# The last retention unit's chain placed ahead of other work, and expert scatters that do not wait for each other

## What was changed

In the retention stage the last unit's values, sums, mean, centering and squares are moved into the slot of its retention, the rest of its group norm, gate and output product go ahead of the router logits of the unit before it, and the choice, places and marks of the routing groups 2 and 3 go behind the last unit's statistics. The last unit gets an own SBUF buffer (`sc[0]`) and own PSUM places for this. In the final experts a scatter no longer waits for the one before it; what waits is the copy into its own index buffer. Tiles of odd number send the rows without a token to a second spare row, NTOK + 1, through a new table `row_odd`.

```diff
+        row_odd = sb("row_odd", [SLOT, max_tiles(*MOE[2]) + AHEAD], I32)
...
+                if self.r == 2:
+                    dve.wait_ge(self.listed, 1)
+                    dve.scalar_tensor_tensor(row_odd[:, 0:T1], row_of[:, 0:T1], float(NTOK), row_of[:, 0:T1], ALU.is_ge, ALU.add).then_inc(self.listed, 1)
...
                 hold(pool, x_in[1 - u], gathered * 16)
-                    pool.tensor_copy(row_put[u][:, :], row_of[:, ds(t, 1)])
+                    if stored is not None:
+                        hold(pool, y_out[u], stored * 16)
+                    pool.tensor_copy(row_put[u][:, :], (row_of, row_odd)[u][:, ds(t, 1)])
                     pool.tensor_copy(row_next[1 - u][:, :], row_of[:, ds(t + AHEAD + 1, 1)]).then_inc(rows_copied, 1)
 
                 def prepare_put(t, u):
-                    pool.tensor_copy(row_put[u][:, :], row_of[:, ds(t, 1)]).then_inc(rows_copied, 1)
+                    hold(pool, y_out[u], last * 16)
+                    pool.tensor_copy(row_put[u][:, :], (row_of, row_odd)[u][:, ds(t, 1)]).then_inc(rows_copied, 1)
...
-                def store_rows(t, u, index, earlier=None):
+                def store_rows(t, u, index):
                     hold(pool, y_made, t + 1)
-                    if earlier is not None:
-                        hold(pool, y_out[1 - u], earlier * 16)
                     pool.indirect_dma_start(out, bass.IndirectOffsetOnAxis(index, 0), yo[u][:, :], None).then_inc(y_out[u], 16)
 
+                hold(pool, route.listed, 2)
...
                         next_rows(t, u, row_next[u][:, 0:1])
-                        store_rows(t - 1, 1 - u, row_put[1 - u][:, 0:1], i)
-                        prepare(t, u, i + 2 + u)
+                        store_rows(t - 1, 1 - u, row_put[1 - u][:, 0:1])
+                        prepare(t, u, i + 2 + u, i)
                         scale(t, u)
...
+            og_all = lambda u: sc[0 if u == last else 1][:, 0:3 * CW]
+            sq_all = lambda u: sc[0 if u == last else 1][:, 3 * CW:6 * CW]
...
+            stat_at = lambda u: ps[:, QK, 480:480 + NG] if u == last else ps[:, Y, 0:NG]
+            out_at = lambda u: ps[0:TR, QK, 0:CT * D].rearrange("p (t n) -> p t n", t=CT) if u == last else y_at
...
 TensorE, order in a slot:
+                    if t == last:
+                        group_var(t)
                     if real(p):
                         turn(2, p, H[:, rows_of(p), :], normed[3])
-                    if real(t):
+                    if real(t) and t < last:
                         group_mean(t)
...
+                    if t == last:
+                        project_out(t, f)
                     if real(p):
                         route_logits(p)
...
                     if real(b):
                         values(b, 1)
-                        if real(f):
-                            scores(b, 2)
+                        scores(b, 2)
+                        if b == last:
+                            values(b, 2)
                         gates(b)
-                    if real(t):
+                        if b == last:
+                            group_mean(b)
+                    if real(t) and t < last:
                         project_out(t, f)
...
 ScalarE, order in a slot:
+                    if b == last:
+                        take_values(b)
                     if real(b):
                         silu(b)
...
+                    if b == last:
+                        squares(b)
                     if real(t):
                         apply(3, t, H[:, rows_of(t), :], R[t % 3])
...
 VectorE, order in a slot:
+                    if t == last:
+                        group_squares(t)
+                        guard(t)
+                        gate_values(t)
+                        take_logits(p)
+                        rank_values(RANKED_WITH[p])
+                        add_out(t)
+                        measure(3, t, R[t % 3])
+                        dve.wait_ge(logits_taken, t)
+                        route.choose(dve, ch, 3)
+                        route.place(dve, ch, 2)
+                        route.mark_slots(dve, 2)
+                        rank_values(3)
+                        route.place(dve, ch, 3)
+                        route.mark_slots(dve, 3)
+                        continue
...
+                    if b == last:
+                        weigh(b, 1)
                     if real(t):
                         gate_values(t)
...
-                    if real(b):
+                    if real(b) and b < last:
                         weigh(b, 1)
...
-                    if real(b) and real(f):
+                    if real(b):
                         weigh(b, 2)
...
+                    if b == last:
+                        group_sums(b)
+                        center(b)
                     if real(t):
                         add_out(t)
                         measure(3, t, R[t % 3])
```

More of the change, by code:

```diff
@@ L1506, in _, with prepare @@
                 last = before_last(pool)
-                def prepare(t, u, gathered):
+                def prepare(t, u, gathered, stored=None):
                     hold(pool, x_in[1 - u], gathered * 16)
-                    pool.tensor_copy(row_put[u][:, :], row_of[:, ds(t, 1)])
+                    if stored is not None:
+                        hold(pool, y_out[u], stored * 16)
+                    pool.tensor_copy(row_put[u][:, :], (row_of, row_odd)[u][:, ds(t, 1)])
                     pool.tensor_copy(row_next[1 - u][:, :], row_of[:, ds(t + AHEAD + 1, 1)]).then_inc(rows_copied, 1)
                 def prepare_put(t, u):
-                    pool.tensor_copy(row_put[u][:, :], row_of[:, ds(t, 1)]).then_inc(rows_copied, 1)
+                    hold(pool, y_out[u], last * 16)
+                    pool.tensor_copy(row_put[u][:, :], (row_of, row_odd)[u][:, ds(t, 1)]).then_inc(rows_copied, 1)
                 def next_rows(t, u, index):
@@ L1549, in _ @@
                         next_rows(t, u, row_next[u][:, 0:1])
-                        store_rows(t - 1, 1 - u, row_put[1 - u][:, 0:1], i)
-                        prepare(t, u, i + 2 + u)
+                        store_rows(t - 1, 1 - u, row_put[1 - u][:, 0:1])
+                        prepare(t, u, i + 2 + u, i)
                         scale(t, u)
                 hold(pool, rows_copied, last * 2 + 1)
-                store_rows(last * 2 - 1, 1, row_put[1][:, 0:1], last)
+                store_rows(last * 2 - 1, 1, row_put[1][:, 0:1])
                 for u in range(2):
@@ L1558, in _ @@
                     hold(pool, rows_copied, last * 2 + u + 2)
-                    store_rows(last * 2 + u, u, row_put[u][:, 0:1], last + u)
+                    store_rows(last * 2 + u, u, row_put[u][:, 0:1])
                 for u in range(2):
@@ L2048, in ffn_and_retention @@
             hidden = sc[0]
-            og_all, sq_all = sc[1][:, 0:3 * CW], sc[1][:, 3 * CW:6 * CW]
-            og = og_all.rearrange("p (g n) -> p g n", g=3)
-            og4 = og_all.rearrange("p (g b n) -> p g b n", g=3, n=L)
+            og_all = lambda u: sc[0 if u == last else 1][:, 0:3 * CW]
+            sq_all = lambda u: sc[0 if u == last else 1][:, 3 * CW:6 * CW]
+            og = lambda u: og_all(u).rearrange("p (g n) -> p g n", g=3)
+            og4 = lambda u: og_all(u).rearrange("p (g b n) -> p g b n", g=3, n=L)
             by_image = lambda x: bc(x.rearrange("p (g b) -> p g b", g=3).unsqueeze(3), [128, 3, CB, L])
@@ L2235, in group_mean @@
                     pe.wait_ge(sums_made, u + 1)
-                    if u > 0:
+                    if u == 0:
+                        pe.wait_ge(mlp_added, 2)
+                    elif u < last:
                         pe.wait_ge(o_added, u)
-                    else:
-                        pe.wait_ge(mlp_added, 2)
-                    pe.matmul(y_stat, tab["head_mean"][:, :], gstat[0], start=True, stop=True).then_inc(mean_ps, 1)
+                    pe.matmul(stat_at(u), tab["head_mean"][:, :], gstat[0], start=True, stop=True).then_inc(mean_ps, 1)
                 def group_var(u):
                     pe.wait_ge(sq_made, u + 1)
-                    if u > 0:
+                    if 0 < u < last:
                         pe.wait_ge(logits_taken, u)
-                    if u - 1 in RANKED_WITH:
+                    if u < last and u - 1 in RANKED_WITH:
                         pe.wait_ge(route.rank_taken, RANKED_WITH[u - 1] + 1)
-                    pe.matmul(y_stat, tab["head_mean"][:, :], gstat[1], start=True, stop=True).then_inc(var_ps, 1)
+                    pe.matmul(stat_at(u), tab["head_mean"][:, :], gstat[1], start=True, stop=True).then_inc(var_ps, 1)
                 def project_out(u, f):
@@ L2255, in project_out @@
                         for k in range(3):
-                            mm = pe.matmul(y_at[:, j, :], og[:, k, j * TR:(j + 1) * TR], tab["wo3"][:, k, :],
```

(57 more changed lines are left out.)

1 line of the change is left out of this document (removed).

## The computation

```python
# token mixer of the last layer (x: images x tokens x 192)
Q = (x @ Wq).reshape(B, T, H, DQK)
K = (x @ Wk).reshape(B, T, H, DQK)
V = (x @ Wv).reshape(B, T, H, DV)
Q = _xpos(Q, 1.0)
K = _xpos(K, -1.0)
scores = jnp.einsum('bihd,bjhd->bhij', Q, K) * DQK ** (-0.5)
scores = scores * _decay_mask(T)[None]
out = jnp.einsum('bhij,bjhv->bihv', scores, V)
...
mean = jnp.mean(g, axis=(2, 3), keepdims=True)      # of one head, over 64 channels and the tokens
var = jnp.var(g, axis=(2, 3), keepdims=True)
g = (g - mean) / jnp.sqrt(var + 1e-05)
...
gate = jax.nn.silu(x @ Wg)
return normed * gate @ Wo

# experts of the last layer
p = jnp.max(probs, axis=-1)
e_idx = jnp.argmax(probs, axis=-1)
...
    h = jax.nn.relu(x @ Wi_e) @ Wo_e
    return (acc + w_e[:, None] * h, None)

# the last two sums and norms
h = _layernorm(h + _L3_attn_ref(h, ...), axis=-1)
h = _layernorm(h + _L3_ffn_ref(h, ...), axis=-1)
```

## The kernel as it stood

| | |
|---|---|
| median of 3 runs | 1112.8 us (1111.37 to 1114.66) |
| the profiled execution's own time | 1107.79 us |
| its span in the profile | 1106.0 us |
| mean granted TensorE clock | 0.912 |
| PE busy | 929.1 us (84%) |
| DVE / ACT / POOL busy | 432.6 / 400.8 / 367.9 us |
| final experts' tiles begin (first gather issued) | 989.14 us |
| last scatter issued | 1097.01 us |

### Its profile

One profiled execution on the slowest core, in us unless ns is written; L12 is line 12 of the kernel. 1 busy time (PEld: TensorE's weight loads), 2 busy tenths in 40 slices (PEclk: granted clock), 3 DMA queues, 4 the chain that ended last, 5 costly groups with the idle time before them and its releaser, 6 DMA issues. The chain is left out here.

```text
span 1106.0 us, 25100 instructions
## 1 busy us (share of the span) xinstructions
PE 929.1 (84%) x8723; PEld 823.7 (74%) x8723; DVE 432.6 (39%) x1283; ACT 400.8 (36%) x1027; POOL 367.9 (33%) x594
## 2 busy tenths in 40 slices
PE   7973999999999469999973998889999999539983
PEld 6963888888898368888863997767777777429873
DVE  3665011111110234455445111346777866562222
ACT  1221444444443144556631442324443442113331
POOL 0436111111111353334111221245655543214653
PEclk9975999999999777999975999989999999759998
DMA  8743788888788350000003796000000000018882
GB/s 252 194 108 94 259 273 264 272 274 279 266 276 268 93 192 22 18 24 18 8 8 91 251 287 205 9 7 6 12 12 12 12 7 7 6 42 276 267 254 93
DMA packets 60237, 147.04 MB, mean 133 GB/s; under 512 B 15354, under 2 KB 35718, under 8 KB 54856
## 3 DMA queue, kind: packets, MB, share of 16 engines
q1 hardware_dynamic: 52504, 132.61, 37.6%
q0 software_dynamic: 6912, 13.06, 4.2%
q10 hardware_dynamic: 752, 0.43, 0.1%
HBM read 129.87 MB, written 16.20 MB: 132 GB/s over the span
## 5 line engine op out<-in xcount | busy, mean ns | idle before, releaser
L1098 PE MATMUL ps<-hid,wB 128*128 128x128 f32 x1216 | 146.2, 279 | 10.4 <-ACT hid L1151 10.4
L1098 PEld LDWEIGHTS ps<-hid,wB 128*128 128x128 f32 x1216 | 140.6, 194 | 16.0 <-ACT hid L1151 15.7
L1010 PE MATMUL ps<-xT,wA 128*128 128x128 f32 x712 | 95.7, 283 | 0.5 <-ACT xT L1144 0.5
L1010 PEld LDWEIGHTS ps<-xT,wA 128*128 128x128 f32 x712 | 91.3, 199 | 1.0 <-ACT xT L1144 0.9
L656 POOL COPY row_next<-row_of 128x1 int32 x50 | 9.1, 182 | 224.6 <-PE ps L1004 224.6
L1157 ACT ACTIVATE hid<-ps,bias 128x128 f32<-128x128 f32 x152 | 43.4, 369 | 100.6 <-PE ps L1098 100.6
L421 POOL DMA_INDIRECT xin<-h_rows,row_next x64 | 64.2, 1003 | 45.6 <-POOL row_next L656 37.8
L1151 ACT ACTIVATE hid<-ps,bias 128x128 f32<-128x128 f32 x152 | 43.5, 368 | 53.2 <-DMA bias<-e_d 39.9
L1195 DVE SCALAR_TENSOR_TENSOR zT<-ps,wC,zhi 64x128 f32<-64x128 f32 x38 | 13.0, 343 | 125.5 <-ACT zhi L1162 125.5
L1015 PE MATMUL ps<-xT,wA 64*128 64x128 f32 x712 | 61.4, 301 | 0.0
L1192 DVE COPY yo<-ps 128x192 f32<-128x192 f32 x38 | 13.6, 358 | 119.1 <-PE ps L1116 119.1
(11 more groups left out here) (348 smaller groups left out, 2082.2 us busy)
## 6 DMA issues: line engine op xcount, KB each, us to landing
wB<-e_b SPq DMA_DIRECT2D x38, 1024.0 KB, 5.2
wA<-e_a SPq DMA_DIRECT2D x36, 576.0 KB, 4.6
wB<-e_b SPq DMA_DIRECT2D x34, 576.0 KB, 5.0
wA<-e_a SPq DMA_DIRECT2D x39, 384.0 KB, 5.0
wC<-e_c SPq DMA_DIRECT2D x38, 224.5 KB
slots_out<-common SPq DMA_DIRECT2D x7, 768.0 KB, 5.6
slots_out<-yo SPq DMA_DIRECT2D x54, 96.0 KB, 4.7
h_rows<-H SPq DMA_DIRECT2D x24, 147.0 KB
```

What stands on the lines that cost most here:

```text
L1010: pe.matmul(out_of(m), w[:, m * 128:(m + 1) * 128], x[:, 0, :], start=(m < 2), stop=False, skip_group_check=True)
L1098: mm = pe.matmul(h2_at(m), w2[:, k, m * 128:(m + 1) * 128], hid[u][:, k, :], start=(k == 0 and m == 0), stop=(k == 3), skip_group_check=True)
```

## Timing with the edit

The kernel now needs 0.75% less time.

The changed kernel takes 1104.2 us (median of 10 runs, 1096.8 to 1111.3), the kernel before took 1113.5 us beside it (10 runs). The ratio is 0.9925, 95% interval 0.9899 to 0.9951: 0.75% faster, 8.4 us of 1113.5. All ratios here compare the fast runs with one another and are not quotients of the medians given beside them, from which they differ by up to 0.2%.

A forecast was written before the change was run, and what follows sets the result against it. The prediction took TensorE's pace, 4.65 us a tile, to bound the changed expert stage. 7.5 us from scatters plus 2.7 from retention made 10.2 us off 1112.8, so 1102.6 us, range 1098.5 to 1107.5.

The forecast's parts named there:

- The step on the retention: Retention stage's end: last unit's result some 3.3 us earlier, part given back to routing work on VectorE; 2.7 us remain.
- The step on the scatters: Last expert stage: with two scatters under way, TensorE's 4.65 us a tile replaces 5.58; 9 us, taken as 7.5.
- The strongest way to end slower: Routing lengthens the chain before the experts by 8 us, scatters stay 5.58 us apart: 1118 us; slower had chance 0.02.
- The last three tiles: End of the expert stage: three more steps of some 4.3 us bring the final scatter from 1075.2 to 1088 us.

## Review

### Why the prediction was right, and which terms were mis-sized

The forecast was 1102.6 us, 10.2 us less than before; measured were 1104.2 us and a ratio of 0.9925, 8.4 us less. The direction and the two sources of the gain were right. What the forecast had wrong is what sets the experts' new pace: it counted on TensorE, and a loop over two buffers sets it. Both terms of the sum were mis-sized, the retention's by 1.6 us too little and the scatters' by 2.9 us too much, so that it is in part luck that the total came within 2 us.

**The main cause.** The kernel is faster because the last unit's chain of the retention stage ends sooner and because the scatters no longer wait for one another. With the retention half alone the kernel was 0.66% faster (interval 0.36 to 0.96%), with the scatter half alone 0.25% (-0.08 to 0.57%), with both 0.75% (0.49 to 1.01%). The stretch from the second-last unit's last rotation to the first gather of the experts takes 75.2 us on the mean in two traces of the old order, and 71.0 us in six traces of the new one: 4.3 us. The stretch from there to the last scatter takes 108.8 us on the mean in two traces with scatters that wait for each other, and 104.2 us in three with the scatter half of the change: 4.6 us. In it the scatters came 5.58 us apart before, and 5.12 and 4.82 us apart in two traces of the change. Together these are 8.9 us beside the 8.4 us of the timing. By its time the retention half is a gain. For the scatter half only the traces show one: its own timing is too coarse, and the times with both halves and with the retention half alone differ by 0.11%, with intervals of 0.3% on each.

**The step on the retention (forecast 2.7 us, 4.3 us in the traces).** I had counted the 3.3 us by which the last unit's second decay product, of three, stood behind the gating of the unit before it, and took 0.6 us off for VectorE's work that now lies behind. The first was right as far as it went. But a second wait was also taken away. In the kernel before, the unit's third decay product (955.88) and with it ScalarE's copy of its values (957.08) stood behind the output product, sum (954.34) and statistics of the unit before it:

```profile
942.94 0.97 DVE L2504 TENSOR_TENSOR rot<-ps,t_cos_qk 128x784 f32<-128x784 f32 x1
...
954.34 0.56 DVE L2546 TENSOR_TENSOR A<-ps,A 98x384 f32<-98x384 f32 x1 [4.65 <-PE ps L2256]
...
955.88 0.53 DVE L2508 TENSOR_TENSOR pT<-ps,t_decayT 98x392 f32<-98x392 f32 x1
...
957.08 0.50 ACT L2332 ACTIVATE sc<-ps 128x392 f32<-128x392 f32 x1 [4.21 <-PE ps L2154]
```

In the changed kernel they come ahead of it:

```profile
939.02 0.96 DVE L2521 TENSOR_TENSOR rot<-ps,t_cos_qk 128x784 f32<-128x784 f32 x1
...
943.71 0.56 DVE L2525 TENSOR_TENSOR pT<-ps,t_decayT 98x392 f32<-98x392 f32 x1
...
945.04 0.50 ACT L2345 ACTIVATE sc<-ps 128x392 f32<-128x392 f32 x1 [15.10 <-PE ps L2162]
```

The copy came 14.1 us after the last unit's third rotation, and now comes 6.0 us after it. The other traces bear this out: 16.7 us in the second one with the old order, 6.0 to 6.3 us in all six with the new one. Of the 8.1 us, 5.5 are left at the sum of the residual. One loss in between is seen in the timeline of the changed kernel:

```profile
958.70 3.65 PE L2264 MATMUL ps<-t_wo,sc 128*98 128x192 f32 x12 [2.45 <-DVE sc L2552]
962.19 0.18 PE L444 MATMUL ps<-mask,before 98*98 98x32 bf16 x1
962.22 0.20 PE L447 MATMUL ps<-earlier,ones 98*98 98x32 bf16 x1
962.26 0.28 PE L450 MATMUL ps<-mask,ones 98*98 98x24 bf16 x3
962.40 0.84 PE L2276 MATMUL ps<-t_gate,hid 96*98 96x8 f32 x8
963.28 0.17 DVE L2568 COPY logits<-ps 98x16 f32<-98x16 f32 x1 [4.63 <-PE ps L2276]
963.37 0.17 DVE L524 TENSOR_TENSOR hid<-hid,ps 98x32 f32<-98x32 f32 x1
963.46 0.55 DVE L2563 TENSOR_TENSOR A<-ps,A 98x384 f32<-98x384 f32 x1
```

The output product (L2264) is done at 962.3, but VectorE's order puts the copy of the other unit's logits (L2568) ahead of the sum (L2563), and these come from TensorE only at 963.28: about 1.1 us of the gain stays there. At the last unit's logits the gain is 4.9 us in this trace, so the routing work that went behind the statistics costs 0.6 us, as I had put it.

**The step on the scatters (forecast 7.5 us, 4.6 us in the traces).** I had expected TensorE's pace of 4.65 us a tile, since two tiles would share one landing and its work in an estimated 9 us. The loop is this: a scatter lands, VectorE's sum may then be written into the same buffer, and its statistics, scale and norm and a gather's issue stand ahead of the next scatter out of that buffer. It is there, but it is 10.4 us in the trace of the change: 6.03 us from the scatter's issue to VectorE's next sum into that buffer, and then 4.40 us of statistics, scale, norm, a gather's issue and the next scatter's issue. I had put those at 3.5 us, and the first at about 5.5. So the scatters came 5.12 and 4.82 us apart in two traces of the change, not 4.65, and over ten tiles this is 2 to 5 us of the forecast. In the second of these traces TensorE was busy 49.38 us of 50, so the loop and TensorE nearly meet there. The landing is not a constant: with scatters that wait for each other the medians were 4.5 and 4.7 us, with the scatter half of the change 5.0 to 5.5 us, while the data rate over the ten tiles rose from 254 and 259 GB/s to between 274 and 282. At a landing of 4.7 us the loop would take an estimated 4.7 us a tile, at 5.5 us it takes 5.1. Whether the higher rate or the second scatter under way makes the landings longer was not tried. The Trainium skill, in "DMA: Bandwidth & Descriptors", section "Latency and other measured facts", puts the HBM access latency at 0.2 us on the mean and 2 us at high load and makes the receipt's round trip the larger part of a DMA's fixed time. The traces agree with the direction between the two kinds of kernel: the busier stage has the longer landings, by 0.3 to 1.0 us. Among the traces of the change they do not: 5.5 us at 274 GB/s, 5.0 us at 282.

**Loop, not transfers.** The loop has a second branch of nearly the same length: the sum also waits for ScalarE, which waits for the gather issued ahead of the scatter. With the scatter half alone the sum waited 10.0 us for landings and 10.6 us for ScalarE over ten tiles. With the sum kept in a buffer of its own, so that it need not wait for the landing, with the scale on GpSimd ahead of the wait for that landing, and with all transfers left in place, VectorE waited for no landing and each of ten sums waited for TensorE, and the pace was 4.79 us at a median landing of 5.6 us; the loop would have given 5.15. The kernel took 1100.8 us where the change took 1103.7 on the same chip, a difference inside the noise. With only 8 rows of 128 in each scatter the landing fell to 4.6 us, the pace was 4.77 us, TensorE was busy 53.89 us of 54, and the stretch took 100.0 us, 7.9 us less than in the kernel before; my forecast had 9 us, and 7.5 after what I took off for waits. With the scatter put ahead of the gather no engine waited for a scatter's landing either, but TensorE waited 5.0 us for gathers (1.5 us in the change) and the pace stayed at 5.14 us: GpSimd's order serves two chains, and each issue put first is 1.4 us on the other. No trace shows TensorE waiting for weights, but for 0.3 us once.

**The strongest way to end slower** was a routing that lengthens the chain by 8 us, with scatters that stay 5.58 us apart. Neither came: 4.3 us were gained on the chain, and the pace is 4.8 to 5.1 us.

**What stays open.** The last three tiles take 12.9 us in the changed kernel, as I had forecast, and 11.1 us in the one before. The agreement is luck: a second trace of the change has 13.5 us, the scatter half alone 14.7, the sum in its own buffer 14.3, and the retention half alone, with scatters that wait for each other, 12.7. All eight traces show TensorE waiting ahead of the last second layer under "issue", which names no releaser, for 1.3 to 3.1 us (1.5 in the kernel before, 2.3 in the change), and no run took that wait away. In the traces with 14.3 and 14.7 us the granted clock was 0.5 after that wait, and the layer's 12 matmuls took 3.87 and 4.18 us where they took 2.19 us at full clock; with the retention half alone (12.7 us) they took 3.64 us, so the clock is not all of it. The stretch up to the first scatter varies from 20.4 to 22.6 us. Its two longest, 22.6 us each, in the change and with the sum in its own buffer, are the two in which the clock had fallen to 0.50 and the second tile's first layer took 2.76 and 2.77 us in place of 1.50. So some of the 105.6 us of the second stretch in the first trace of the change is the clock and not the loop; why the clock fell in these and not in the others is open.

### What to carry to other kernels

When a wait is taken off one place, look for every other place that waits for the same event: here the sum into the same buffer kept waiting for the landing, and the loop over two buffers, landing plus all work from the buffer's release to its next scatter, set the new pace. Write that loop out term by term from the timeline, with the issues of other DMAs that stand in the engine's order between, and use the landing of the busier stage. In a software pipeline's last slots, place the last unit's operations ahead on every engine, and follow each of its inputs: two waits were in its way, and the second was worth at least as much as the first.

### What the runs showed of the hardware

- A scatter of 8 rows of 768 bytes landed in a median of 4.6 us. One of 128 rows took 5.0 to 5.6 us with the same number of scatters under way, and 4.5 and 4.7 us where each waited for the one before. The rows are a small part of the landing.
- TensorE's clock at the start of the expert stage went up and could fall back. In the changed kernel the granted clock was 1.00 (2.4 GHz) from 989 to 992 us, then TensorE stood idle 1.8 us for a gather, and the 12 matmuls of the next first layer took 2.76 us, with 0.57 granted from 992 to 995. In the kernel before, with 0.8 us of idling at that place, they took 1.50 us at 1.00. The length of this idle time alone does not decide it: in the other traces the clock fell after 1.59 us of idling (2.77 us for the 12 matmuls, with the sum in its own buffer) and stayed at 1.00 after 1.67 to 2.33 us in five.

```profile
989.00:992.00 3.00, 1.57 (x29) 1.32 (x28) 0.55 (x3) 0.87 (x2) 0.00 (x0) 1.00 0.96 352
992.00:995.00 3.00, 2.63 (x13) 2.59 (x14) 0.15 (x1) 1.00 (x3) 0.00 (x0) 0.57 0.66 245
```
